# Another opening for a one-core attention and feed-forward kernel: halved first loads, scale chains in columns of their own, three half tiles evicted by VectorE

## The edit

The first two tiles of x are loaded as two halves of 1,024 columns, each half with a semaphore. ScalarE waits for the two reciprocals only, and VectorE puts the derivation of the other constants between the statistics of tile 0. `x_scale` writes the columns of its own pair's slots, so that the chain of a pair no longer waits for the roundings of the pair before it. For tiles 1, 2 and 3 ScalarE evicts the left half of the transposes only, and VectorE the right half (`transposed_right`). The programs of ScalarE, VectorE and TensorE are put in a new order up to tile 3; in TensorE's, tile 2 is transposed between the third and fourth quarter, and tile 3 after the product of tile 2. In VectorE's, `x_partial(2, 1)` and `x_scale(2)` stand behind `transposed_right(3)`.

```diff
                 if m >= 4:
                     sp.wait_ge(x_rounded, m - 3)
-                sp.dma_start(x_in[:, m % 4], x_rows[m * P:(m + 1) * P, :]).then_inc(x_loaded[m % 4], 16)
+                left = 0
+                if m < 2:
+                    left = D // 2
+                    sp.dma_start(x_in[:, m, 0:left], x_rows[m * P:(m + 1) * P, 0:left]).then_inc(x_left[m], 16)
+                sp.dma_start(x_in[:, m % 4, left:D], x_rows[m * P:(m + 1) * P, left:D]).then_inc(x_loaded[m % 4], 16)
 
             def first_ctx(v, slot):
                 if v >= 4:
...
-                act.activation(x_q, x_in[:, slot], ACT.Relu, bias=small[:, 6, a:a + 1],
-                               scale=small[:, 5, a:a + 1]).then_inc(x_rounded, 1)
+                act.activation(x_q, x_in[:, slot], ACT.Relu, bias=small[:, 6, slot:slot + 1],
+                               scale=small[:, 5, slot:slot + 1]).then_inc(x_rounded, 1)
                 if load is not None:
...
+
+            def transposed_left(m):
+                act.wait_ge(u1T_done, m * 2 + 1)
+                act.activation(u1T_rows(0, m, 0), tp[0][:, :], ACT.Copy).then_inc(u1T_ready, 2)
 
...
-            act.wait_ge(drv_ready, 1)
+            act.wait_ge(inv_ready, 2)
             round_ctx(0, 0)
             round_x(0, 0, None)
             round_ctx(0, 1)
             round_x(0, 1, None)
             transposed_x(0, 0, 0)
-            transposed_x(0, 1, 0)
+            round_ctx(1, 0)
+            transposed_left(1)
             round_x(1, 0, None)
-            round_ctx(1, 0)
+            round_ctx(1, 1)
+            transposed_left(2)
+            act.wait_ge(drv_ready, 1)
+            shift_rows(0)
             round_x(1, 1, None)
-            round_ctx(1, 1)
-            shift_rows(0)
-            transposed_x(1, 0, 0)
-            transposed_x(1, 1, 0)
+            transposed_left(3)
             spread_shift(0)
...
-            def x_partial(pair, a):
+            def x_partial(pair, a, chunks=range(NC)):
                 slot = 2 * (pair % 2) + a
-                dve.wait_ge(x_loaded[slot], 16 * (pair // 2 + 1))
-                for c in range(NC):
+                if pair == 0 and chunks[-1] < NC // 2:
+                    dve.wait_ge(x_left[slot], 16)
+                else:
+                    dve.wait_ge(x_loaded[slot], 16 * (pair // 2 + 1))
+                for c in chunks:
                     last = nc.vector.bn_stats(bn_x[:, a, c, :], x_in[:, slot, c * N:(c + 1) * N])
-                if a == 1:
+                if a == 1 and chunks[-1] == NC - 1:
                     last.then_inc(xstat_link, 1)
 
             def x_scale(pair):
                 base = pair * XL
-                if not (isinstance(pair, int) and pair == 0):
-                    dve.wait_ge(x_rounded, pair * 2)
+                cols = slice(2 * (pair % 2), 2 * (pair % 2) + 2)
+                if pair >= 2:
+                    dve.wait_ge(x_rounded, pair * 2 - 2)
                 dve.wait_ge(xstat_link, base + 1)
                 nc.vector.memset(small[:, 4, :], EPS)
                 for a in range(2):
                     last = nc.vector.bn_aggr(mv_x[:, a, :], bn_x[:, a].rearrange("p c k -> p (c k)"))
                 last.then_inc(xstat_link, 1)
                 dve.wait_ge(xstat_link, base + 2)
-                TT(small[:, 0, 0:2], mv_x[:, :, 1], small[:, 4, 0:2], ALU.add).then_inc(xstat_link, 1)
+                TT(small[:, 0, cols], mv_x[:, :, 1], small[:, 4, cols], ALU.add).then_inc(xstat_link, 1)
                 dve.wait_ge(xstat_link, base + 3)
-                rsqrt(slice(0, 2), xstat_link, base + 3)
-                TS(small[:, 5, 0:2], small[:, 1, 0:2], inv1, None, ALU.mult).then_inc(xstat_link, 1)
+                rsqrt(cols, xstat_link, base + 3)
+                TS(small[:, 5, cols], small[:, 1, cols], inv1, None, ALU.mult).then_inc(xstat_link, 1)
                 dve.wait_ge(xstat_link, base + (5 + 3 * NEWTON))
-                TT(small[:, 3, 0:2], mv_x[:, :, 0], small[:, 5, 0:2], ALU.mult).then_inc(xstat_link, 1)
+                TT(small[:, 3, cols], mv_x[:, :, 0], small[:, 5, cols], ALU.mult).then_inc(xstat_link, 1)
                 dve.wait_ge(xstat_link, base + (6 + 3 * NEWTON))
-                TS(small[:, 6, 0:2], small[:, 3, 0:2], -1.0, par[:, 1:2], ALU.mult, ALU.add).then_inc(xstat_link, 1)
+                TS(small[:, 6, cols], small[:, 3, cols], -1.0, par[:, 1:2], ALU.mult, ALU.add).then_inc(xstat_link, 1)
+
+            def transposed_right(m):
+                dve.wait_ge(u1T_done, m * 2 + 2)
+                nc.vector.tensor_copy(u1T_rows(0, m, 1), tp[1][:, :]).then_inc(u1T_low, 1)
 
             def take_x(pair, slot):
                 m = pair * 2 + slot
...
-            links = [0]
-
-            def link(ins):
-                links[0] += 1
-                ins.then_inc(drv_link, 1)
-                dve.wait_ge(drv_link, links[0])
-
+            z1_, z2_ = par[:, 1:2], par[:, 3:4]
             dve.wait_ge(par_loaded, 64)
-            nc.vector.reciprocal(inv1, par[:, 0:1])
-            nc.vector.reciprocal(inv2, par[:, 2:3])
-            link(TT(s12, par[:, 0:1], par[:, 2:3], ALU.mult))
-            for c_, z_ in ((c1, par[:, 1:2]), (c2, par[:, 3:4])):
-                link(TS(c_, z_, 0.0, 255.0, ALU.max, ALU.min))
-                link(TS(c_, c_, ROUND, None, ALU.add))
-                link(TS(c_, c_, ROUND, None, ALU.subtract))
-            TT(d2, c2, par[:, 3:4], ALU.subtract)
-            link(TT(d1, c1, par[:, 1:2], ALU.subtract))
+            nc.vector.reciprocal(inv1, par[:, 0:1]).then_inc(inv_ready, 1)
+            nc.vector.reciprocal(inv2, par[:, 2:3]).then_inc(inv_ready, 1)
+            TT(s12, par[:, 0:1], par[:, 2:3], ALU.mult)
+            TS(c1, z1_, 0.0, 255.0, ALU.max, ALU.min)
+            TS(c2, z2_, 0.0, 255.0, ALU.max, ALU.min).then_inc(drv_link, 1)
+            x_partial(0, 0, range(0, 1))
+            dve.wait_ge(drv_link, 1)
+            TS(c1, c1, ROUND, None, ALU.add)
+            TS(c2, c2, ROUND, None, ALU.add).then_inc(drv_link, 1)
+            x_partial(0, 0, range(1, 2))
+            dve.wait_ge(drv_link, 2)
+            TS(c1, c1, ROUND, None, ALU.subtract)
+            TS(c2, c2, ROUND, None, ALU.subtract).then_inc(drv_link, 1)
+            x_partial(0, 0, range(2, 3))
+            dve.wait_ge(drv_link, 3)
+            TT(d2, c2, z2_, ALU.subtract)
+            TT(d1, c1, z1_, ALU.subtract).then_inc(drv_link, 1)
+            x_partial(0, 0, range(3, 4))
+            dve.wait_ge(drv_link, 4)
             TS(kd1, d1, float(D), None, ALU.mult)
             TT(s12d2, s12, d2, ALU.mult)
             TS(d1c, d1, -1.0 / COPIES, None, ALU.mult).then_inc(drv_ready, 1)
+            x_partial(0, 1, range(0, 2))
+            x_partial(0, 1, range(2, 4))
+            dve.wait_ge(inv_ready, 2)
+            x_scale(0)
             dve.wait_ge(drv_ready, 1)
-
-
-            x_partial(0, 0)
-            x_partial(0, 1)
-            x_scale(0)
             dve.wait_ge(const_set, 3)
             nc.vector.tensor_reduce(out=low_rows, in_=ident_f[:, :].rearrange("p (g k) -> p g k", k=COLS)[:, :, COPIES:COLS],
                                     axis=AX.XY, op=ALU.add).then_inc(low_rows_ready, 1)
             take_ctx(0, 0, 0, 0)
             take_x(0, 0)
-            x_partial(1, 0)
+            x_partial(1, 0, range(0, 2))
             take_ctx(0, 1, 0, 1)
+            x_partial(1, 0, range(2, 4))
             take_x(0, 1)
             x_partial(1, 1)
             x_scale(1)
+            take_ctx(1, 0, 0, 2)
+            transposed_right(1)
             take_x(1, 0)
-            take_ctx(1, 0, 0, 2)
             x_partial(2, 0)
+            take_ctx(1, 1, 0, 3)
+            transposed_right(2)
+            shift_low(0)
             take_x(1, 1)
-            take_ctx(1, 1, 0, 3)
+            transposed_right(3)
             x_partial(2, 1)
             x_scale(2)
             for s in range(B * NC):
                 b, c = s // NC, s % NC
-                shift_low(s)
+                if s > 0:
+                    shift_low(s)
                 if s == WPREP:
                     weights_words(0)
                 if s == NC + 1:
...
                 m = pair * 2 + slot
                 pe.wait_ge(u1_ready, m + 1)
                 for a in range(2):
-                    if not (isinstance(m, int) and m == 0):
+                    if a == 1 and 2 <= m <= 4:
+                        pe.wait_ge(u1T_low, m - 1)
+                    elif m > 0:
                         pe.wait_ge(u1T_ready, m * 2 + (a - 1))
                     for t in range(T // 2):
                         k = a * T // 2 + t
@@ -1081,6 +1112,8 @@
                 b = s // NC
                 if s % NC == 0:
                     pe.wait_ge(u1T_ready, (j * I + (RT * b + i + 1)) * 2)
+                    if s == 0 and j == 0:
+                        pe.wait_ge(u1T_low, i)
                 if not (isinstance(h, int) and h == 0):
```

(17 more changed lines are left out.)

## The computation

```python
def fake_quant(x, scale, zp):
    q = jnp.clip(jnp.round(x / scale + zp), 0.0, 255.0)
    return (q - zp) * scale
# x: (2, 1024, 2048)   ctx: (2, 2048, 2048)
x = x + matmul(fake_quant(layernorm(x), s1, z1), fake_quant(ctx, s2, z2))
w = block_dequantize_3bit(weight_q3, weight_norm).reshape(2048, 2048)
x = x + einsum('bsi,oi->bso', layernorm(x), w) + bias
```

## The kernel as it stood

| | |
|---|---|
| time of the profiled execution | 973.67 us |
| its span | 971.6 us |
| PE busy | 930.2 us (96%) |
| DVE busy | 516.2 us (53%) |
| ACT busy | 246.8 us (25%) |
| PE idle from the start until the first transposes | 21.3 us |
| PE busy in 20 to 30 us | 6.51 us |
| PE busy in 30 to 40 us | 5.76 us, granted clock 0.83 |
| PE busy in 40 to 50 us | 7.91 us |
| DVE and ACT busy in 40 to 50 us | 9.23 and 7.70 us |
| one eviction of half a tile by ACT (L449, 128x1024) | 1.02 us |

### Profiler output for the unedited kernel

The page is one execution under the profiler, slowest core; times in us unless marked ns, Lnnn a source line. Parts: engine busy times, 40 slices in busy tenths (PEclk is TensorE's granted clock), DMA queues, the critical chain, the costliest instruction groups (busy, mean ns, idle before and its releaser), DMA issues.

```text
span 971.6 us, 11799 instructions
## 1 busy us (share of the span) xinstructions
PE 930.2 (96%) x4856; PEld 433.9 (45%) x4856; DVE 516.2 (53%) x938; ACT 246.8 (25%) x166; POOL 126.5 (13%) x146
## 2 busy tenths in 40 slices
PE   0699999999999999999999999999999999999998
PEld 0355454444444444444444444444444444444443
DVE  5787945567888986937444633515235152431111
ACT  3787775332553221201111101101010110100000
POOL 0000000262000000024323213030220302000000
PEclk9999999999999999999999999999999999999999
DMA  8898867899569531247786846555455653433110
GB/s 312 312 319 301 287 209 245 298 405 341 192 145 175 141 87 44 66 144 209 202 225 194 220 139 166 146 174 133 148 158 144 191 133 120 96 68 77 49 43 32
DMA packets 129689, 172.27 MB, mean 177 GB/s; under 512 B 76145, under 2 KB 78193, under 8 KB 123377
## 3 DMA queue, kind: packets, MB, share of 16 engines
q1 hardware_dynamic: 41136, 85.74, 28.5%
q10 hardware_dynamic: 81216, 52.43, 20.5%
q0 software_dynamic: 7296, 33.56, 9.5%
HBM read 104.60 MB, written 50.33 MB: 159 GB/s over the span
## 4 chain that ended last, share of the span: by engine, by line
PE 85%; DMA 6%; ACT 4%; DVE 3%; issue 2%; ACTq 0%; SPq 0%; DVEq 0%
PE acc L1098 23%; PE acc L1099 23%; PE acc L1097 23%; PE acc L1064 15%; DMA yT<-in_ctx 5%; ACT full L431 2%; ACT full L439 1%; DVE bn_x L647 1%; DMA W<-in_x 1%; ACT W L449 1%; PE psC L1057 1%; PE tpB L1034 0%; PE tpA L1034 0%; PE psC L1041 0%; PE psC L1078 0%
## 5 line engine op out<-in xcount | busy, mean ns | idle before, releaser
L1097 PE MATMUL acc<-W,yT 128*128 128x512 f16 x1024 | 388.1, 379 | 0.0
L1098 PE MATMUL acc<-W,yT 128*128 128x512 f16 x1024 | 388.1, 379 | 0.0
L1099 PE MATMUL acc<-W,yT 128*128 128x512 f16 x1024 | 388.1, 379 | 0.0
L1064 PE MATMUL acc<-W 128*128 128x512 f16 x1024 | 230.6, 383 | 0.0
L969 DVE SCALAR_TENSOR_TENSOR resid<-acc,drv,resid 128x512 f32<-128x512 f32 x64 | 48.1, 752 | 308.0 <-PE acc L1099 307.2
L1099 PEld LDWEIGHTS acc<-W,yT 128*128 128x128 f16 x1024 | 100.2, 98 | 120.8
L1097 PEld LDWEIGHTS acc<-W,yT 128*128 128x128 f16 x1024 | 100.2, 98 | 120.6
L1098 PEld LDWEIGHTS acc<-W,yT 128*128 128x128 f16 x1024 | 100.2, 98 | 120.6
L1064 PEld LDWEIGHTS acc<-W 128*128 128x128 f16 x1024 | 98.8, 98 | 119.6 <-issue 6.2
L431 ACT ACTIVATE full<-yT,par,drv 128x2048 int16<-128x2048 f32 x32 | 66.9, 2089 | 29.5 <-DMA yT<-in_ctx 23.3
L499 ACT ACTIVATE rows<-full,small 128x2048 f16<-128x2048 f32 x6 | 23.2, 3866 | 189.2 <-DMA yT<-rows 139.8
(11 more groups left out here) (131 smaller groups left out, 580.8 us busy)
## 6 DMA issues: line engine op xcount, KB each, us to landing
yT<-in_ctx ACTq DMA_DIRECT2D x26, 1024.0 KB, 7.3
x_scratch<-resid SPq DMA_DIRECT2D x64, 256.0 KB, 5.7
resid<-x_scratch SPq DMA_DIRECT2D x64, 256.0 KB, 4.1
out<-resid SPq DMA_DIRECT2D x64, 256.0 KB, 2.5
W<-in_x SPq DMA_DIRECT2D x8, 1024.0 KB, 9.5
W<-in_x ACTq DMA_DIRECT2D x8, 1024.0 KB, 7.8
yT<-in_ctx SPq DMA_DIRECT2D x6, 1024.0 KB, 13.6
full<-x_scratch SPq DMA_DIRECT2D x6, 1024.0 KB, 7.3
```

What stands on the lines that cost most here:

```text
L1064: last = nc.tensor.matmul(acc[i][:, :], u1T_rows(s // NC, r, None)[:, t * P:(t + 1) * P], u2[:, s % 2, t, :], start=(t == 0), stop=(t == T ...
L1097: nc.tensor.matmul(acc[bank][:, :], yh, wh, start=(t == 0), stop=False)
L1098: nc.tensor.matmul(acc[bank][:, :], yh, wl, start=False, stop=False)
L1099: last = nc.tensor.matmul(acc[bank][:, :], yl, wh, start=False, stop=(t == T - 1))
```

## A guess before measuring

Until about 69 us the VectorE-ScalarE hand-over preparing x tiles was taken to bind, TensorE behind it. Pair 2's scales 8 us late, less 1.7 us of waits, leave TensorE about 6 us late: 980.5 us, range 976 to 985.

## Measured

The edit cost 0.52% of the run time.

The changed kernel took 979.29 us (median of 5 runs, 979.15 to 980.59) against 974.65 us for the kernel before (974.4 to 975.17): a ratio of 1.0052, with a 95% interval of 1.0041 to 1.0064. It is slower by about 4.6 us. Timed once more in another series, it took 980.9 us against 974.01 us, a ratio of 1.0081 (1.0064 to 1.0098). So the loss is some 4.6 to 6.9 us, and the two series mark how well it is known.

What follows compares the result with a forecast made beforehand.

Steps and rivals of the forecast that it cites:

- TensorE's product of tile 2 starts near 43 us in place of 47.3, and that doesn't help: Opening, TensorE's new order: tile 2's product starts near 43 us, not 47.3; 4 us won, not expected to survive.
- The sum from the scales of pair 1 to those of pair 2: Opening, counted from pair 1's scales near 30.1 us: puts pair 2's near 53.5 us, 8 us later than 45.6 before.
- The eviction: VectorE's eviction of tile 3's right half, after tile 3's transposes and ahead of tile 5's statistics: 1.1 us.
- The scales of pair 1 come 0.8 us sooner: Opening: tile 0 is rounded about 0.8 us sooner, so pair 1's scales come near 30.1 us instead of 30.9.
- From pair 2's scales to tile 6's product 1.7 us of waits fall away, so TensorE is 6 us late there: Up to tile 6's product, 69.2 us before: VectorE and ScalarE work unchanged, waits 1.7 us less, TensorE about 6 us late.
- Nothing behind gives it back: Behind tile 6's product TensorE runs almost without a gap, so its lateness of about 6 us reaches the end.

## Afterwards

### Why the prediction was right, and where its steps missed

The main cause of the 4.6 us: the change put VectorE's statistics of tile 5 and the scale chain of tiles 4 and 5 behind the eviction of half of tile 3, which waits for TensorE to transpose tile 3, and TensorE does that only behind the product of tile 2. VectorE's rows come in the order of its program: the statistics of tile 5 start at 48.47 us, right behind that eviction, which had waited 2.75 us for TensorE. Their data had been there for long: with these two steps moved forward in the program, the same statistics ran at 36.87 us. So ready work stood in line behind a wait for another engine. The scales were finished 8.75 us later than before (last step at 54.11 in place of 45.36 us), ScalarE was idle for 5.35 us and TensorE for 5.39 us until tile 4 came. With those two steps alone moved forward again, the kernel took 975.6 us, 1.3 us above the kernel before (974.2 in that series). With them held back until tile 3 was transposed, in the kernel before, whose loads, evictions and TensorE order stayed as they were, it took 977.3 us, 3.1 us above it. The halved loads are not the cause: with the first loads whole again and all else changed, the kernel took 982.4 us.

Point by point:

- "TensorE's product of tile 2 starts near 43 us in place of 47.3, and that doesn't help": it started at 42.9 us, and TensorE idled for 5.39 us at the hand-over of tile 4. The gain was real and was waited away.
- The sum from the scales of pair 1 to those of pair 2: right as a whole (54.3 us when done, where 53.5 had been forecast; the stated terms in fact add up to 53.9), with errors in its terms that partly cancel. Clip and eviction of tile 1 took 1.25 us (forecast 1.9); the rest of the quarters with tile 2's transposes 9.5 us (32.98 to 42.52; forecast 10); row sums, product and transposes of tile 3 5.3 us (forecast 5); the eviction 0.69 us (forecast 1.1); statistics and chain 5.9 us (forecast 5.8).
- The eviction was mis-sized: 1.1 us lies near the 1.02 us that ScalarE takes for the same half tile, and VectorE took 0.69. The Trainium skill, "VectorE: DVE Perf Modes", section "Why PSUM operands drop a tier", says that an operand in PSUM still leaves VectorE a mode of two elements per cycle, but none of the higher ones and none for 32-bit data. That fits a copy of 1,024 fp16 columns in 0.69 us, but no row here tells in which mode it ran.
- "The scales of pair 1 come 0.8 us sooner": they came 0.7 us later in the trace (31.35 against 30.65 us). Counted from the landing of the parameters, pair 0's scales came 0.6 us sooner (9.9 us behind it in place of 10.5) and pair 1's 0.7 us sooner (22.5 in place of 23.2). The parameters themselves landed 1.4 us later, and most of that need not come from the halved loads: the kernel before with only the one wait added has the old loads, and there they landed at 8.55 us.
- "From pair 2's scales to tile 6's product 1.7 us of waits fall away, so TensorE is 6 us late there": only 0.7 us fell away (22.9 us in place of 23.6), and the product started 8.0 us late (77.19 against 69.16). The landing was 1.4 us late in this trace, so about as much of the 8.0 us goes with it.
- "Nothing behind gives it back": this step failed. TensorE's wait for a context unit ahead of step 6 was 2.13 us before and 0.98 and 0.99 us in the two traces of the changed kernel, so about 1.15 us came back. In the kernel before, the load of that unit was issued at 226.25 us and its rounding began, released by the landing, at 237.40. In the first trace of the changed kernel these are 235.08 and 243.82 us, 2.4 us less from issue to rounding; the issue itself was 8.8 us later, and VectorE clipped the unit 0.3 us after it was rounded. In the second trace they are 232.32 and 242.91 us, only 0.6 us less. So the two equal waits came about differently, and over all seven traces the wait goes from 0.98 to 2.89 us: whether the short one belongs to this kernel stays open. Why the load lands faster isn't shown either: other transfers in flight at the time were not taken away.

So the time came out 1.2 us below the forecast of 980.5 us in one series of runs (979.3) and 0.4 us above it in another (980.9): a start later than expected and about 1.2 us given back pull it opposite ways. That the number is this close is in part luck; the mechanism is what held.

The Trainium skill, "Perfetto Trace Analysis", section "Optimization Strategy" (under performance opportunities), advises to take the gaps on the engine that matters within a regime, name the semaphore that ends each, and ask how the dependency could start sooner. That is how the cause shows here: two gaps of 5.4 us, on ScalarE and on TensorE, lead back to one place in VectorE's program.

What stays open: the last 1.3 us with the two steps moved forward (with the statistics of tile 6 moved forward as well the kernel took 975.3 us, still 1.3 us above the kernel before), and why the same kernel differs from the kernel before by 4.6 us in one series and by 6.9 us in another.

### What to carry to other kernels

When an engine is handed a new task that waits for another engine, look at what stands behind it in that engine's program: independent work there now waits too, and if a later hand-over needs it, the wait comes back as idle time elsewhere. Put work whose inputs are ready ahead of the wait, not behind it. An earlier product on TensorE is worth nothing if what TensorE needs next comes no sooner.

### What the runs showed that had not been expected

The parameters' first small loads landed between 7.43 and 8.88 us in the seven traces, and with the same loads at 7.43 and 8.55 us; a gain of half a microsecond in an opening can't be read from one pair of traces without counting from such a mark.

Tile 6's product takes 16 matmuls. It ran in 5.12 us in the first of two traces of the changed kernel and in 3.62 us in the second. The windows around it, first trace and then second (columns: stretch, length, busy time of PE, PEld, DVE, ACT and POOL with counts, granted clock, DMA share, GB/s):

```profile
77.00:82.50 5.50, 5.50 (x34) 2.52 (x33) 4.96 (x20) 5.04 (x4) 0.00 (x0) 0.71 0.96 322
```

```profile
77.40:81.00 3.60, 3.60 (x26) 1.72 (x23) 3.41 (x10) 3.14 (x3) 0.00 (x0) 1.00 0.97 335
```

The granted clock, averaged over the stretch, was 0.71 in one and 1.00 in the other. The mean below 1.00 means that part of the product ran at the lower of the two levels (1.2 and 2.4 GHz), behind a wait of 1.66 us for ScalarE; in the second trace a wait of 1.38 us stood at the same place and the clock stayed up. The length of the wait alone doesn't tell which it will be: with the first loads whole the wait was 1.66 us too, and the product took 3.62 us. Nor does the recorded clock of a short stretch always fit the durations: in that same kernel 8 matmuls took 3.59 us at 36.2 us, where they take 1.90 elsewhere in that trace, and the clock recorded for 33.8 to 41.9 us is 1.00. From tile 4's clip to step 1 it took 29.2 us in the three traces with a slow product of tile 6 (the kernel before, the changed one's first, and the one with the two steps moved forward) and 27.6 us in three of the four with a fast one (28.5 us in the other, where step 1 waited for a context unit). So 1.6 us of any single trace here goes with the speed of that one product, which is why step 1 started sooner in the second trace of the changed kernel.
